# Moving row normalisation, low halves and half of each swap between the engines of a transformer layer

### Which function is being tuned?

```python
h = layernorm(x) * (1 + ca) + sa                     # x: 2 x 1024 x 256
q, k, v = h @ Wq + bq, h @ Wk + bk, h @ Wv + bv      # 16 query heads, 4 key heads of 128
q, k = rope(q), rope(k)                              # re = xe*cos - xo*sin; ro = xe*sin + xo*cos
scores = where(allowed, q @ k.T / sqrt(128), -inf)   # j <= i and i - j <= 64
x = x + ga * (softmax(scores) @ v @ Wo + bo)
h = layernorm(x) * (1 + cb) + sb
weights = top2_mask(probs) * probs                   # probs = softmax(30 * tanh(h @ w_gate / 30))
x = x + gb * sum(weights[e] * (silu(h @ w1[e]) * (h @ w3[e])) @ w2[e] for e in range(8))
```

### Which lines change?

For units from 0 on, the low halves of rotated entries are formed by GpSimd; before that VectorE still forms them. ScalarE normalises all four heads of a unit, where GpSimd had two of them. Of each swap, ScalarE writes partitions 0 to 63 and VectorE partitions 64 to 127, where ScalarE wrote both; GpSimd waits for both.

```diff
+def low_by_vector(k):
+
+    return k < 0
...
 # TensorE, transposed(k)
                 pe.wait_ge(s_normalized, k + 1)
-                pe.wait_ge(s_normalized_act, k + 1)
...
 # ScalarE, swap(e)
                 bank = ring[n % 2]
-                A(z[0:64], bank[64:P, :], ACT.Identity, bias=bias_c[64:P, col:col + 1])
-                A(z[64:P], bank[0:64, :], ACT.Identity, bias=bias_c[0:64, col:col + 1]).then_inc(s_swapped, 1)
+                A(z[0:64], bank[64:P, :], ACT.Identity, bias=bias_c[64:P, col:col + 1]).then_inc(s_swapped, 1)
...
 # ScalarE, slot k
                     act.wait_ge(s_summed, k + 1)
                     if k >= 2:
                         act.wait_ge(s_probs_t, k - 1)
-                    for j in range(ACT_HEADS):
+                    for j in range(4):
                         last = A(probs[:, k % 2, j, :], exps[:, k % 2, j, :], ACT.Copy,
                                  scale=inv_sum[:, k % 2, j:j + 1])
-                    last.then_inc(s_normalized_act, 1)
+                    last.then_inc(s_normalized, 1)
...
 # VectorE
+            def swap_too(e):
+
+                r, n = ROPED_AT[e], NTH[e]
+                col = bias_of(e)
+                dve.wait_ge(s_ring_filled, n + 1)
+                if r >= NZ:
+                    before, value = rotated(ROPED[r - NZ])
+                    dve.wait_ge(before, value)
+                V.tensor_scalar(zrot[64:P, r % NZ, :], ring[n % 2][0:64, :], bias_c[0:64, col:col + 1], None, ALU.add
+                                ).then_inc(s_swapped_too, 1)
...
 # VectorE, slot k, behind the reciprocal of the row sums
                 for e in RING.get(k - 2, ()):
-                    if e in SPLIT_AT:
+                    if e in SPLIT_AT and low_by_vector(k - 2):
                         low(e)
+                for e in RING.get(k, ()):
+                    if e in ROPED_AT:
+                        swap_too(e)
...
 # GpSimd, slot k, between the addition of slot k-1's entry and the sine of slot k's
-                if 0 <= k < UNITS:
-                    pool.wait_ge(s_summed, k + 1)
-                    if k >= 2:
-                        pool.wait_ge(s_probs_t, k - 1)
-                    Q.tensor_tensor(probs[:, k % 2, ACT_HEADS:], exps[:, k % 2, ACT_HEADS:],
-                                    inv_sum[:, k % 2, ACT_HEADS:].unsqueeze(2).to_broadcast([P, 4 - ACT_HEADS, P]),
-                                    ALU.mult).then_inc(s_normalized, 1)
+                for e in RING.get(k - 2, ()):
+                    if e in SPLIT_AT and not low_by_vector(k - 2):
+                        n = SPLIT_AT[e]
+                        (hi, src), (lo, _) = dest(e, 0), dest(e, 1)
+                        pool.wait_ge(s_split_hi, n + 1)
+                        pool.wait_ge(s_split_lo, n)
+                        Q.tensor_tensor(lo, src, hi, ALU.subtract).then_inc(s_split_lo, 1)
...
                         pool.wait_ge(s_swapped, r + 1)
+                        pool.wait_ge(s_swapped_too, r + 1)
                         Q.tensor_tensor(z, z, sin_s[:, half * 512:(half + 1) * 512], ALU.mult
```

More of the change, by code:

```diff
@@ L109 @@
 assert sorted(X_ORDER) == list(range(3 * NX)) and sum(SPLIT_X.values(), []) == list(range(LATE_X))
-ACT_HEADS = 2
 ROPE_IN = 16 * 5
@@ L302, in layer_kernel @@
         s_swapped = sem("swapped")
+        s_swapped_too = sem("swapped_too")
         s_turned = sem("turned")
@@ L314, in layer_kernel @@
         s_normalized = sem("normalized")
-        s_normalized_act = sem("normalized_act")
         s_probs_t = sem("probs_t")
@@ L842, in _ @@
                         act.wait_ge(s_normalized, k - 1)
-                        act.wait_ge(s_normalized_act, k - 1)
                     for j in range(4):
```

### What does the profiler show before the change?

One profiled execution on the slowest core, in us unless ns is written; L12 is line 12 of the kernel. 1 busy time (PEld: TensorE's weight loads), 2 busy tenths in 40 slices (PEclk: granted clock), 3 DMA queues, 4 the chain that ended last, 5 costly groups with the idle time before them and its releaser, 6 DMA issues.

```text
span 770.2 us, 13835 instructions
## 1 busy us (share of the span) xinstructions
PE 585.1 (76%) x4211; PEld 394.0 (51%) x4245; DVE 550.0 (71%) x945; ACT 483.8 (63%) x1223; POOL 380.5 (49%) x336
## 2 busy tenths in 40 slices
PE   4945998899897878898777777520799999999900
PEld 3423665566674655675445565320466666666600
DVE  5687988889989999888989877998233333333346
ACT  3758899899897877898777787743133333333321
POOL 1476568776566668577587541574022222222224
PEclk9969999999999999999999998855799999999965
DMA  9710020000100000200000054653111111111163
GB/s 328 231 46 0 2 56 1 1 1 1 43 7 2 1 29 28 56 2 1 0 29 29 1 169 160 205 186 109 33 53 49 53 54 49 54 52 50 41 200 127
DMA packets 35063, 48.93 MB, mean 64 GB/s; under 512 B 5310, under 2 KB 26176, under 8 KB 34753
## 3 DMA queue, kind: packets, MB, share of 16 engines
q1 hardware_dynamic: 31600, 39.85, 16.6%
q0 software_dynamic: 3408, 8.41, 3.1%
HBM read 32.63 MB, written 12.60 MB: 59 GB/s over the span
## 4 chain that ended last, share of the span: by engine, by line
DVE 30%; PE 30%; ACT 18%; issue 11%; DMA 4%; POOL 3%; SPq 3%; POOLq 0%; ACTq 0%; DVEq 0%
ACT exps L845 10%; DVE q_s L1125 5%; PE score L514 3%; DVE neg_max L1187 3%; DVE arot L1092 3%; PE o_ps L514 3%; PE o_ps L515 2%; PE o_ps L516 2%; PE t_ps L729 2%; PE score L515 2%; PE y L514 2%; PE score L516 2%; PE y L515 2%; PE y L516 2%; POOL routed L1364 2%
## 5 line engine op out<-in xcount | busy, mean ns | idle before, releaser
L1388 POOL TENSOR_TENSOR zrot<-zrot,sin_s 128x512 f32<-128x512 f32 x80 | 112.5, 1415 | 33.1 <-ACT zrot L822 33.1
L845 ACT ACTIVATE exps<-score,neg_max 128x128 f32<-128x128 f32 x256 | 90.5, 367 | 59.5 <-DVE neg_max L1187 59.2
L1427 POOL DMA_INDIRECT results<-q_s,hT x39 | 38.4, 985 | 161.0 <-ACT q_s L930 161.0
L1374 POOL TENSOR_TENSOR arot<-arot,zrot 128x512 f32<-128x512 f32 x65 | 86.3, 1328 | 53.9 <-DVE arot L1092 52.7
L1379 POOL TENSOR_TENSOR probs<-exps,inv_sum 128x256 f32<-128x256 f32 x64 | 61.0, 953 | 85.4 <-DVE inv_sum L1220 85.3
L514 PE MATMUL ring<-hT,region 128*128 128x512 f16 x160 | 64.0, 400 | 50.1 <-DVE arot L1092 45.2
L676 PE MATMUL y<-region,att 128*128 128x256 f16 x768 | 97.2, 278 | 0.7 <-DVE att L1211 0.7
L924 ACT ACTIVATE q_s<-t_ps 128x512 f16<-128x512 f32 x39 | 23.3, 597 | 103.6 <-PE t_ps L729 103.6
L676 PEld LDWEIGHTS y<-region,att 128*128 128x128 f16 x768 | 76.5, 100 | 11.3 <-DVE att L1211 0.9
L1315 DVE SCALAR_TENSOR_TENSOR q_s<-y,q_s 128x512 f32<-128x512 f32 x39 | 27.0, 691 | 61.7 <-PE y L516 61.7
L1300 DVE TENSOR_TENSOR q_s<-t_ps,q_s 128x512 f16<-128x512 f32 x39 | 27.0, 692 | 60.7 <-ACT q_s L924 60.7
(11 more groups left out here) (206 smaller groups left out, 1728.9 us busy)
## 6 DMA issues: line engine op xcount, KB each, us to landing
hT<-routed SPq DMA_DIRECT2D x39, 128.5 KB, 2.0
region<-results SPq DMA_DIRECT2D x16, 256.0 KB, 5.8
region<-region SPq DMA_DIRECT2D x12, 256.0 KB, 4.3
stage<-in_w SPq DMA_DIRECT2D x6, 512.0 KB, 5.5
hT<-in_w SPq DMA_DIRECT2D x6, 512.0 KB, 5.3
arot<-in_w SPq DMA_DIRECT2D x6, 512.0 KB, 4.0
q_s<-in_w SPq DMA_DIRECT2D x6, 512.0 KB, 5.2
x_s<-in_x SPq DMA_DIRECT2D x4, 512.0 KB, 7.1
```

The costliest lines, as they stand in the source:

```text
L845: last = A(exps[:, k % 2, j, :], score[k % 2][:, j * P:(j + 1) * P], ACT.Exp, bias=neg_max[:, k % 2, j:j + 1], accum_out=row_sum[:, k % 2, ...
L1374: Q.tensor_tensor(a, a, zrot[:, r % NZ, :], ALU.add).then_inc(s_rotated_pool, 1)
L1388: Q.tensor_tensor(z, z, sin_s[:, half * 512:(half + 1) * 512], ALU.mult).then_inc(s_turned, 1)
```

### How long did it take before?

| | |
|---|---|
| time, median of 3 | 772.06 us (771.49 to 772.37) |
| the profiled execution's own time | 772.06 us |
| span of the profiled execution | 770.2 us |
| busy share: TensorE, VectorE, ScalarE, GpSimd | 76%, 71%, 63%, 49% |
| chain that ended last | VectorE 30%, TensorE 30%, ScalarE 18%, issue 11%, DMA 4%, GpSimd 3% |
| GpSimd's normalisation of two heads (L1379) | 64 times, 953 ns each, 61.0 us |
| low half of a query entry on VectorE (L1125) | 64 times, 957 ns each, 61.1 us |

### What was expected?

VectorE, busy 91.42 of 100 us, was taken to set the pace in the 64 attention units. Of 33 us relief, two thirds to three quarters, about 23 us, becomes time, with nothing from start or expert stage: 749 us, range 738 to 763.

### Faster or slower?

New time over old: 1.0022, so close to no change.

The changed kernel took 774.38 us (median of 20 runs, 772.18 to 776.32), against 772.01 us for the kernel before in the same series: a ratio of 1.0022, 95% interval 1.0012 to 1.0033. It is slower by about 1.7 us, where 749 us was forecast.

What follows compares the result with a forecast made beforehand.

Steps and rivals of the forecast that it cites:

- the forecast's rate: Attention units: VectorE relieved of 15 to 18 us per 32 units, 30 to 36 us in all.
- VectorE loses the low halves, 44.8 us: Units from 200 to 420 us: low halves leaving VectorE free 33.4 + 11.4 = 44.8 us of it.
- Two thirds to three quarters: Attention units: this share of 33 us of VectorE relief becomes time saved, about 23 us.
- near 82%: Attention units: VectorE's busy share after the change, level with TensorE and ScalarE.
- no more than 742 ns: 200 to 420 us: price of each of 40 half swaps VectorE gains, 29.7 us at most, more likely 27 us.
- should not show: Units: low halves take about 1.27 us each on GpSimd, but are wanted about a slot later, so no cost.
- Nothing from the start: Start and expert stage: no time gained or lost, as their work is nearly unchanged.
- a wash: 200 to 420 us: ScalarE gives back 26.6 us of swaps and takes 62 more heads, 24.4 us.
- The strongest way to the other side: 64 units: serial heads add 0.1 us each, GpSimd's slowing of VectorE cancels the relief: 779 us; chance of slower 0.09.

### Why was the prediction wrong?

The forecast was 749 us, 23 us faster; the kernel became 1.7 us slower. The main cause is that VectorE's relief was priced by mean durations and not by what it was worth on the path, while the work handed to VectorE and GpSimd in return was priced too low or at nothing. From unit 8 to unit 55 VectorE's busy time fell by 9.5 us, where the forecast's rate gives 22 to 26, and these units took only 2.9 us less (320.61 us against 323.55). The start lost 4.8 us and the last units about 2.3. Moving only the low halves to GpSimd made the kernel 10.4 us faster (762.12 us); the half swaps and the four heads took 12.1 us back.

- **"VectorE loses the low halves, 44.8 us" in 32 units: mis-sized, the step that failed first.** The forecast used mean durations of 1043 and 1429 ns. The median query low half took 662 ns; the longer ones in the units all ended 0.55 or 0.56 us after a GpSimd operation, so their length was a wait. Cutting 56 of them to 8 of 512 columns, with nothing put in their place, made the kernel before only 16.5 us faster, 0.29 us each.
- **"Two thirds to three quarters" of the relief becomes time: too much.** It was under a third (2.9 of 9.5 us). With the 56 low halves cut, 24 of 52 distances between row maxima changed by less than 0.25 us; in units 40 and 41, which took 5.91 us each with and without the low halves, ScalarE was busy 11.44 of 11.60 us. The forecast's VectorE "near 82%" does not follow from its own relief either, which gives 83 to 85; measured were 88.
- **Half swap "no more than 742 ns": right as a duration, wrong as a balance.** It measured 742 ns. But a low half mostly took 662 ns, so in most units VectorE exchanged one operation for another of about the same length. Cutting the half swaps of 56 entries to 8 columns made the changed kernel 7.6 us faster.
- **The low halves on GpSimd "should not show": wrong.** Cutting them to 8 columns gave 7.8 us back, with VectorE's and ScalarE's work the same. TensorE's waits for them fell from 4.2 to 1.0 us, and VectorE's operations on SBUF, which wait while GpSimd works, lost 5.8 us of busy time; how the 7.8 us divide between the two stays open. The residual addition of one unit had stretched from 3.26 to 4.84 us, behind an addition, a low half and a sine product in a row. The Trainium skill, "SBUF — State Buffer", section "Who interferes with whom", says that a VectorE instruction with two SBUF inputs contends with a GpSimd instruction that reads SBUF, and one with at most one SBUF input, outside VectorE's two-port modes, does not. The trace agrees on the first, and on operations that read PSUM: the cosine product, whose first input is in PSUM, took 742 ns before and 744 ns after. But a normalising into `stage` with one SBUF tensor as input took 0.40 to 1.36 us in the changed kernel; whether it ran in a two-port mode no run shows.
- **"Nothing from the start": wrong by 5.1 us.** Before unit 0 the swaps are on VectorE too, ahead of weight splits in its program order, and it waited 2.90, 1.74 and 0.91 us for TensorE's projections. With these swaps back on ScalarE unit 0 began at 55.52 us instead of 60.28, and the kernel took 768.32 us.
- **ScalarE "a wash": near enough in the middle, wrong in the last units.** From unit 8 to unit 55 ScalarE's busy time even fell by 9.6 us. In the last six units no query or key is projected, so there is no swap to give up, and two added heads delay the expert weights that ScalarE rounds next. The last five distances between row maxima grew from 29.28 to 31.53 us; with GpSimd sharing the heads in four of these units, and the start put back, they took 30.01 us.
- **The strongest way to the other side** was named as four heads in series together with GpSimd's work slowing VectorE, 779 us. GpSimd's part was right in kind. The heads' cost was seen at the end only, and a delay of 0.1 us in every unit is not there (units 39 and 23 took 5.12 and 5.13 us to the next row maximum before and after). No run moved the heads alone, so what they cost or gave in the middle stays open.

The single prices do not add up exactly: 10.4 us of gain against 7.6, 5.1 and 2.3 us of cost would leave 4.6 us of loss, where 1.7 was measured. The interval of the 10.4 us alone, 6.9 to 13.9, covers the difference; no run took it apart.

### What carries over to other kernels?

Price an operation that is to leave an engine by its median and by the units in which that engine sets the pace, not by its mean over a stretch; a mean that is well above the median can hold a wait, as it did here, and the wait need not leave with the instruction: cut to 8 columns, 24 of 56 still waited. An operation that moves in has to be looked at in every stage where it then stands in program order, the start and the end too, where the work it was to replace is absent. And an engine with idle time is not free if its operations make those of the relieved engine wait.

### What did the runs show of the hardware?

Where GpSimd's operations followed each other without a break, VectorE's waiting instruction sometimes got its turn between them and sometimes did not. It did not in a residual addition that ended 0.56 us after the last of three in each of three kernels: 297.98 us behind an end at 297.42 in the kernel before, 302.40 behind 301.84 in the changed one, 295.69 behind 295.13 with GpSimd's low half cut. In all three GpSimd had issued an indirect DMA directly before the three operations. It did in nine low halves of the kernel before that took 1.61 us. This is one on VectorE, with GpSimd's timeline beside it:

```profile
177.98 1.61 DVE L1125 TENSOR_TENSOR q_s<-arot,q_s 128x512 f16<-128x512 f32 x1
```

```profile
177.77 1.27 POOL L1374 TENSOR_TENSOR arot<-arot,zrot 128x512 f32<-128x512 f32 x1 [3.48 <-DVE arot L1092]
179.00 1.06 POOL L1379 TENSOR_TENSOR probs<-exps,inv_sum 128x256 f32<-128x256 f32 x1
```

The low half ends at 179.59 us, 0.55 us after GpSimd's addition (179.04), while GpSimd's normalising, which followed without a break, took 1.06 us instead of the 0.63 beside the residual addition. Why a turn comes in one place and not in the other stays open. The Trainium skill, "SBUF — State Buffer", section "🎯 Summary: rules for kernel authors", says that where the two contend the second one to issue blocks until the first finishes. The nine low halves agree; in the residual addition a run of GpSimd operations acted like one long one.

A VectorE instruction of 8 columns, 134 ns at its shortest, took 499 ns on average in the low halves' place from 200 to 420 us, and the long ones ended 0.02 or 0.03 us after a GpSimd operation; so in that place its length is mostly GpSimd's.
